# Graph network kernel: rounds of twelve blocks, a later and steady stream of first-step sums, and another order in the last step

**Profile.** One profiled execution on the slowest core, in us unless ns is written; L12 is line 12 of the kernel. 1 busy time (PEld: TensorE's weight loads), 2 busy tenths in 40 slices (PEclk: granted clock), 3 DMA queues, 4 the chain that ended last, 5 costly groups with the idle time before them and its releaser, 6 DMA issues.

```text
span 681.0 us, 8401 instructions
## 1 busy us (share of the span) xinstructions
PE 610.7 (90%) x3365; PEld 312.7 (46%) x3365; DVE 323.9 (48%) x618; ACT 215.2 (32%) x393; POOL 17.0 (3%) x35
## 2 busy tenths in 40 slices
PE   0166888888889999999999999999999999999994
PEld 0143555545555445444455444454444454444452
DVE  5769899999993573022223022224022224022224
ACT  0646556666653542111112121112112212021111
POOL 3500000000000000000000000000000000000000
PEclk9989699999999999999999999999999999999997
DMA  5207767866866022000013000004000005300001
GB/s 147 57 13 132 140 123 139 133 129 127 145 129 114 10 39 49 1 0 1 0 30 67 0 0 0 0 15 81 0 0 0 0 2 84 106 1 15 17 16 51
DMA packets 124158, 36.02 MB, mean 53 GB/s; under 512 B 115707, under 2 KB 122906, under 8 KB 124124
## 3 DMA queue, kind: packets, MB, share of 16 engines
q1 hardware_dynamic: 123404, 33.94, 26.1%
q0 software_dynamic: 720, 1.61, 0.9%
HBM read 5.28 MB, written 1.60 MB: 10 GB/s over the span
## 4 chain that ended last, share of the span: by engine, by line
PE 69%; DVE 25%; ACT 2%; DMA 2%; SPq 1%; issue 0%; ACTq 0%
PE ps L972 39%; DVE adj L561 21%; PE ps L935 4%; PE ps L942 4%; PE ps L938 4%; PE ps L936 4%; PE ps L941 4%; PE ps L939 4%; PE ps L875 3%; ACT adj L695 1%; PE ps L891 1%; DMA adj<-in_x_dram 1%; DVE work L561 1%; DVE adj L459 1%; PE ps L867 1%; DVE adj L505 1%
## 5 line engine op out<-in xcount | busy, mean ns | idle before, releaser
L972 PE MATMUL ps<-adj,msgs 126*128 126x504 f16 (+2 forms) x1400 | 270.0, 352 | 0.0
L972 PEld LDWEIGHTS ps<-adj,msgs 126*128 126x128 f16 (+1 forms) x1400 | 126.9, 98 | 143.9 <-issue 12.8
L601 DVE SCALAR_TENSOR_TENSOR work<-ps,cols,work 128x504 f32<-128x504 f32 (+1 forms) x35 | 23.9, 682 | 288.6 <-ACT work L757 288.6
L561 DVE TENSOR_TENSOR adj<-work,adj 128x1536 f16<-128x1536 f16 (+3 forms) x253 | 151.2, 674 | 1.8 <-PE ps L867 1.8
L741 ACT ACTIVATE msgs<-ps 128x450 f16<-128x450 f32 x174 | 93.8, 546 | 69.6 <-PE ps L867 66.3
L767 ACT ACTIVATE work<-ps,cols 128x504 f32<-128x504 f32 (+1 forms) x28 | 17.7, 634 | 286.3 <-PE ps L942 255.1
L867 PE MATMUL ps<-adj 128*128 128x150 f16 x1006 | 84.4, 224 | 26.6 <-DVE adj L561 20.7
L867 PEld LDWEIGHTS ps<-adj 128*128 128x128 f16 x1006 | 64.6, 100 | 78.6 <-DVE adj L561 55.7
L891 PE MATMUL ps<-adj,msgs 126*128 126x504 f16 x288 | 84.4, 380 | 0.6 <-DMA msgs<-adj 0.6
L607 DVE TENSOR_TENSOR work<-hT,work 128x504 f32<-128x504 f32 (+1 forms) x35 | 21.8, 624 | 28.8 <-ACT work L761 28.8
L875 PE MATMUL ps<-hT,WmT 128*128 128x504 f32 (+1 forms) x70 | 34.1, 570 | 0.0
(11 more groups left out here) (119 smaller groups left out, 329.7 us busy)
## 6 DMA issues: line engine op xcount, KB each, us to landing
msgs<-in_x_dram SPq DMA_DIRECT2D x1, 1512.0 KB
out_dram<-msgs SPq DMA_DIRECT2D x6, 252.0 KB
msgs<-msgs SPq DMA_TRANSPOSE x28, 3.2
adj<-msgs SPq DMA_TRANSPOSE x25, 5.6
adj<-in_L_gnn_W_ih_dram SPq DMA_DIRECT2D x1, 192.0 KB, 3.8
adj<-in_L_gnn_W_hh_dram SPq DMA_DIRECT2D x1, 192.0 KB, 4.7
adj<-in_dst_dram,adj POOLq DMA_INDIRECT x10, 2.7
msgs<-adj SPq DMA_TRANSPOSE x7, 3.5
```

Source lines behind the costliest of these rows:

```text
L561: ins = nc.vector.tensor_tensor(slot[q][:, at:at + rows * width].rearrange("p (t j d) -> p t j d", t=rows, d=2), key.broadcast_to(shape), ...
L972: last = nc.tensor.matmul(bank[:, 0:w], msgs[0:ROWS[k], mpart(0, k, part):mpart(0, k, part) + H], adj[0:ROWS[k], k * RS + TW * j:k * RS + ...
```

**Old kernel.**

| what | value |
|---|---|
| time, median of 3 runs | 683.27 us (682.53 to 684.71) |
| the profiled execution's own time | 682.8 us |
| its span | 681.0 us |
| PE busy | 610.7 us, 90% |
| DVE busy | 323.9 us, 48% |
| ACT busy | 215.2 us, 32% |
| chain that ended last | PE 69%, DVE 25%, ACT 2%, DMA 2% |
| largest lines of the chain | PE L972 39%, DVE L561 21% |

**Computes.**

```python
h = jnp.maximum(_layernorm(x, axis=-1), 0.0)
def step(h, _):
    messages = h[col] @ W_msg.T + b_msg
    agg = jax.ops.segment_sum(messages, row, num_segments=num_nodes)   # row = src, col = dst (sorted)
    gi = agg @ W_ih.T + b_ih
    gh = h @ W_hh.T + b_hh
    r = sigmoid(i_r + h_r); z = sigmoid(i_z + h_z); n = tanh(i_n + r * h_n)   # thirds of gi and gh
    return (1.0 - z) * n + z * h
x + (step applied 5 times to h)
```

**Change tried.** Blocks up to 456 are compared in 38 rounds of twelve, the other 65 in rounds of six (the last has five), each kind with two slots of its own. First messages are made after every third batch in place of every second. The first step's sums start at batch 30 in place of 21, two per batch without a fixed pause, and wait for the message transposes one group at a time. In the last step the order around tiles 5 and 6 (counted from 0) is another on TensorE, ScalarE and VectorE. The cut diff:

```diff
@@ sizes
-    NQ = (NBAT + 1) // 2
-    QCOUNT = [sum(COUNT[2 * q:2 * q + 2]) for q in range(NQ)]
...
-    H0_BEFORE = {0: (0, 1), 1: (2, 3, 4), 2: (5, 6)}
+    H0_BEFORE = {0: (0,), 1: (1, 2), 2: (3, 4), 3: (5, 6)}
...
+    BIG, SMALL = 4 * BATCH, 2 * BATCH
+    NBIG = PER * SLOT_AT * BATCH // BIG + 2
+    ROUND = [(BIG * q, BIG) for q in range(NBIG)]
+    ROUND += [(b, min(SMALL, NB - b)) for b in range(BIG * NBIG, NB, SMALL)]
+    NQ = len(ROUND)
...
+    LO_AFTER = {2: (0,), 3: (1, 2), 4: (3,), 5: (4,), 6: (5, 6)}
+    COUNT_AFTER, FLAG_AFTER = 0, 5
+    SUMS_FROM, LEAD, QUOTA = 30, 14, 2
...
-        slot = [held if q % 2 == 0 else ahead if q < Q0 else keys[:, 0:SLOT] for q in range(NQ)]
+        slot = [big[q % 2] if q < NBIG else (spent, held)[(q - NBIG) % 2] for q in range(NQ)]
@@ sync
-                if k == NCH - LATE:
-                    sp.wait_ge(blocks_done, 2 * Q0)
@@ vector: onehots, and what follows a round
-                    v.wait_ge(blocks_done, 2 * q - 2)
-                n, b0 = QCOUNT[q], 2 * BATCH * q
+                    v.wait_ge(blocks_done, BATCHES[q - 2])
+                b0, n = ROUND[q]
...
-                if q == 1:
+                if q == COUNT_AFTER:
                     count_found()
-                if 2 <= q < NT + 2:
-                    lo_part(q - 2, q - 2, init_bank[q - 2], featT0)
-                if q == NT + 2:
+                for j in LO_AFTER.get(q, ()):
+                    lo_part(j, j, init_bank[j], featT0)
+                if q == FLAG_AFTER:
@@ vector: last step
                         if last:
-                            if j >= 1:
+                            if 1 <= j < NT - 1:
                                 add_x(j - 1)
+                            if j == NT - 2:
+                                add_x(j)
@@ scalar
-                if b % 2 == 1 and b < 2 * NT:
-                    j = b // 2
+                if b % 3 == 0 and 3 <= b < 3 * NT + 3:
+                    j = b // 3 - 1
                     hi_part(j, j, init_bank[j], featT0)
...
-                        if j < NT - 1:
+                        if j < (NT - 2 if last else NT - 1):
                             evac(g0 + j + 1, WIDTH[j + 1], psAgg[(j + 1) % 2])
                         gates(g0 + j, WIDTH[j])
+                        if last and j == NT - 2:
+                            evac(g0 + j + 1, WIDTH[j + 1], psAgg[(j + 1) % 2])
@@ tensor: batches, messages and sums
+            SUMS = [(k, part, j) for k in range(NCH - HELD) for part in range(2) for j in range(EARLY)]
...
+            def early_sum(k, part, j):
+
+                if part == 0 and j == 0:
+                    if k % TQ == 0:
+                        pe.wait_ge(msg_turned[k // TQ], 16)
+                    turned(k)
...
             for b in range(NBAT):
                 count_blocks(b)
-                if b < 2 * NT and b % 2 == 0:
-                    first_messages(b // 2)
+                if b % 3 == 2 and b < 3 * NT:
+                    first_messages(b // 3)
...
-                if i == 0:
-                    if k == 0:
-                        for j in range(NT):
-                            pe.wait_ge(msg_turned[j], 16)
-                        pe.wait_ge(flag_ready, 1)
-                    turned(k)
-                if i < 6:
-                    sum_chunk(k, EARLY_SUMS[2 * i:2 * i + 2])
+                if b == SUMS_FROM:
+                    pe.wait_ge(flag_ready, 1)
+                    pe.wait_ge(msg_lo, NT)
+                for _ in range(QUOTA if b >= SUMS_FROM else 0):
+                    if summed < len(SUMS) and b >= PER * (SUMS[summed][0] + 1) + LEAD:
+                        early_sum(*SUMS[summed])
+                        summed += 1
@@ tensor: steps
-                    for j in range(NT):
-                        if j < NT - 1:
-                            if j >= 1:
-                                pe.wait_ge(aggT_ready, past(g0 + j))
-                            aggregate(j + 1, 12 if j == 0 else 0, NCH)
-                        if last or j < NT - 1:
-                            gru(g0 + j, j)
-                        if 1 <= j < NT - 1:
+                    for j in range(NT - 1):
+                        if j >= 1:
+                            pe.wait_ge(aggT_ready, past(g0 + j))
+                        ahead = 12 if last and j == NT - 2 else NCH
+                        aggregate(j + 1, 12 if j == 0 else 0, ahead)
+                        gru(g0 + j, j)
+                        if j >= 1:
                             pe.wait_ge(h_ready, past(g0 + j))
...
-                for j in range(NT - 2, NT):
-                    pe.wait_ge(h_ready, past(NT * (STEPS - 1) + j + 1))
-                    pe.wait_ge(out_added, j)
-                    out_transpose(j)
+                aggregate(NT - 1, 12, NCH)
+                pe.wait_ge(h_ready, past(STEPS * NT - 1))
+                pe.wait_ge(out_added, NT - 2)
+                out_transpose(NT - 2)
+                gru(STEPS * NT - 1, NT - 1)
+                pe.wait_ge(h_ready, past(STEPS * NT))
+                pe.wait_ge(out_added, NT - 1)
+                out_transpose(NT - 1)
```

More of the change, by code:

```diff
@@ L59, in gnn_gated_recurrent_kernel @@
     LASTBAT = [min(PER * (k + 1), NBAT) - 1 for k in range(NCH)]
-    NQ = (NBAT + 1) // 2
-    QCOUNT = [sum(COUNT[2 * q:2 * q + 2]) for q in range(NQ)]
     SW = (BLK * HB, (BLK - LOW1) * HB)
-    AT_S0 = 2 * BATCH * NS * P
-    AT_S1 = AT_S0 + 2 * BATCH * SW[0]
-    SLOT = AT_S1 + 2 * BATCH * SW[1]
     CBANK = (4, 5)
-    LATE = 2
     HELD = 1
-    H0_BEFORE = {0: (0, 1), 1: (2, 3, 4), 2: (5, 6)}
+    H0_BEFORE = {0: (0,), 1: (1, 2), 2: (3, 4), 3: (5, 6)}
     H0_AT = 16
-    Q0 = 80
-    LAG = 3
+    SLOT_AT = 21
+    BIG, SMALL = 4 * BATCH, 2 * BATCH
[3 more added lines that the diff above has]
+    NQ = len(ROUND)
+    BATCHES = [(b0 + n + BATCH - 1) // BATCH for b0, n in ROUND]
+    ROUND_OF = [q for q, (_, n) in enumerate(ROUND) for _ in range((n + BATCH - 1) // BATCH)]
+    LAST = NQ - 1
+    PER_BLOCK = NS * P + SW[0] + SW[1]
+    LO_AFTER = {2: (0,), 3: (1, 2), 4: (3,), 5: (4,), 6: (5, 6)}
+    COUNT_AFTER, FLAG_AFTER = 0, 5
+    SUMS_FROM, LEAD, QUOTA = 30, 14, 2
     EARLY = 6
     HELD_MSGS = 5
-    assert QCOUNT[-1] < 2 * BATCH and KC == GRP * BLK and GRP == PER * BATCH and BATCH * SW[0] <= 512
-    assert 2 * Q0 <= PER * (NCH - LATE) + 6 and SLOT <= 2 * BATCH * (Q0 - 2) * 2 * NS * 2
+    assert KC == GRP * BLK and GRP == PER * BATCH and BATCH * SW[0] <= 512 and len(ROUND_OF) == NBAT
+    assert ROUND[-1][1] < SMALL and BIG * NBIG // BATCH < PER * (SLOT_AT + 1)
     ET = E // 125
@@ L151, in gnn_gated_recurrent_kernel @@
         iota = adj[:, NCH * RS - SW[0]:NCH * RS]
-        held = adj[:, (NCH - 1) * RS:(NCH - 1) * RS + SLOT]
-        ahead = adj[:, (NCH - 2) * RS:(NCH - 2) * RS + SLOT]
-        slot = [held if q % 2 == 0 else ahead if q < Q0 else keys[:, 0:SLOT] for q in range(NQ)]
-        assert SLOT + SW[0] <= RS and 2 * RS <= NCH * 2 * H
+        big = [adj[:, SLOT_AT * RS + i * BIG * PER_BLOCK:SLOT_AT * RS + (i + 1) * BIG * PER_BLOCK] for i in range(2)]
+        held = adj[:, (NCH - 1) * RS:(NCH - 1) * RS + SMALL * PER_BLOCK]
+        spent = keys[:, 0:SMALL * PER_BLOCK]
+        slot = [big[q % 2] if q < NBIG else (spent, held)[(q - NBIG) % 2] for q in range(NQ)]
+        assert SLOT_AT * RS + 2 * BIG * PER_BLOCK + SW[0] <= NCH * RS and SMALL * PER_BLOCK + SW[0] <= RS
+        assert NBIG % 2 == 0 and SMALL * PER_BLOCK <= BIG * NBIG * NS * 4 and 2 * RS <= NCH * 2 * H
+        AT_S0 = [(BIG if q < NBIG else SMALL) * NS * P for q in range(NQ)]
+        AT_S1 = [at + (BIG if q < NBIG else SMALL) * SW[0] for q, at in enumerate(AT_S0)]
         featT0 = [adj[:, H0_AT * RS + 2 * TQ * P * j:H0_AT * RS + 2 * (TQ * j + len(CHUNKS[j])) * P] for j in range(NT)]
@@ L569, in onehots @@
                 if q >= 2:
-                    v.wait_ge(blocks_done, 2 * q - 2)
-                n, b0 = QCOUNT[q], 2 * BATCH * q
+                    v.wait_ge(blocks_done, BATCHES[q - 2])
+                b0, n = ROUND[q]
                 of = keys5[:, b0:b0 + n]
                 compare(q, 0, n * NS, P, of[:, :, :, 1:2, :].rearrange("p b s w d -> p (b s) w d"), 0)
-                compare(q, AT_S0, n, SW[0], of[:, :, 0, 0:1, :], 0)
-                if q < NQ - 1:
-                    compare(q, AT_S1, n, SW[1], of[:, :, 1, 0:1, :], LOW1 * HB, last=True)
-                else:
-                    compare(q, AT_S1, n - 1, SW[1], of[:, 0:n - 1, 1, 0:1, :], LOW1 * HB)
-                    compare(q, AT_S1 + (n - 1) * SW[1], 1, SW[0], of[:, n - 1:n, 1, 0:1, :], 0, last=True)
+                compare(q, AT_S0[q], n, SW[0], of[:, :, 0, 0:1, :], 0)
+                if q < LAST:
+                    compare(q, AT_S1[q], n, SW[1], of[:, :, 1, 0:1, :], LOW1 * HB, last=True)
+                else:
+                    compare(q, AT_S1[q], n - 1, SW[1], of[:, 0:n - 1, 1, 0:1, :], LOW1 * HB)
```

(43 more changed lines are left out.)

**Estimate beforehand.** VectorE, making one-hot tiles, was taken to bound the kernel until about 210 us, TensorE the later steps. Terms -8.1 - 1.8 + 0.9 + 0.5 - 1.2 = -9.7 us, from 683.3 to 673.5 us, range 671.0 to 677.0.

**Outcome.** New time over old: 0.9921, so faster.

The changed kernel took 678.12 us (median of 4 runs, 677.53 to 678.59) against 683.31 us before (4 runs, 682.53 to 684.71): ratio 0.9921, 95% interval 0.9903 to 0.9939. That is 5.2 us less where 9.7 were forecast, and outside the forecast's range of 671.0 to 677.0 us.

The account below looks back on a forecast made before the run.

Parts of the forecast that it names:

- The main cause of the gain: Comparisons on VectorE: 87 rounds become 49, each merged pair saving 0.21 us of fixed cost, minus 8.1 us in all.
- what the larger rounds would cost in waits: New costs on VectorE: plus 0.9 us where rounds shrink and plus 0.5 us for sums starting at a half clock.
- where rounds shrink: At the change to six-block rounds VectorE wants a slot after 1.8 us, TensorE finishes there after 2.6: plus 0.9 us.
- a half clock: First step's sums on TensorE start at a half clock: plus 0.5 us, an estimate.
- A wait that was to vanish: VectorE's idle time near 77 us, put down to TensorE awaiting all message transposes at batch 21: minus 1.8 us.
- The last step: Tile 5's sigmoid ahead of tile 6's eviction: 2.4 us gained, half given back at tile 6's gates, minus 1.2 us.
- The strongest way to no gain: TensorE falls behind in large rounds, 0.92 us a batch: 9.3 us lost, 683 us; within 0.3% was given 0.05.

**Why the prediction was right in direction and wrong in size.**

**The main cause of the gain was named rightly.** VectorE bounds the first 210 us, and each comparison has a fixed cost beyond its columns. Doubling the round saves 0.20 us per merged pair (two rounds of 1.789 us against one of 3.38), 7.5 us for 38 pairs. With rounds of six put back and all else kept the kernel took 685.07 us instead of 678.12, more than the 683.3 us of before, so the larger rounds are the whole gain, and the rest of the change by itself cost about 1.8 us (interval 0.9 to 3.3). The forecast had 8.1 us, from 0.213 us a pair; the measured 0.198 us makes 0.6 us less.

That is 66 ns for each comparison saved. The Trainium skill, in "Vector Engine (DVE) Microarchitecture Reference", section "Measured stream behaviour on trn2", puts the fixed cost of a built-in operation at about 75 ns after queue overlap, measured on 32-bit streams. The 66 ns of these fp16 comparisons come near it.

**The step that failed: what the larger rounds would cost in waits.** The forecast took off VectorE's 1.8 us of idle time and added 1.4 us of new waits: 0.9 us where rounds shrink, 0.5 us for a half clock. VectorE idled 4.2 us, so this term was 2.8 us too small. Its six waits were 1.08 us where rounds shrink, near the forecast's 0.9 (whose own working, 2.6 less 1.8 us, gives 0.8); 0.56 us at 100.68 us and 0.38 us at 182.18 us behind transposes, at full clock; 1.20 and 0.59 us at the start of the sums, where a late transpose and a half clock met; and 0.35 us near 60 us, behind a pair of message products that took 2.01 us at the lower clock.

The transposes are a resource that the forecast did not put a time on. ScalarE stages a chunk in one of two buffers, and may start on one when the transpose of the chunk two before has landed. That took 5.6 to 7.4 us, before and after. Two things put it on the path:

- The pace. Seven batches, one chunk, took 3.5 x 1.789 = 6.26 us of comparisons before and 7/4 x 3.38 = 5.92 us now, so the slack over the usual 5.6 us went from 0.7 to 0.3 us. Behind 90 us, ScalarE waited 6.1 us for transposes, against 2.7 us before and 2.3 us with rounds of six put back.
- The late start. The first message was transposed at 60.6 us in place of 55.4 us, and the first chunk, behind it on the same queue, at 62.0 us in place of 58.2 us. This does not hang on the pace alone: with rounds of six put back, which have the pace of before, ScalarE still waited 6.5 us for transposes ahead of 84 us (5.5 us in the changed kernel), and VectorE idled 2.1 us between 69 and 73.3 us with the first chunk's transpose in the chain ahead of it.

A third staging buffer for the first 20 chunks brought ScalarE's waits on transposes from 11.6 to 1.8 us and the kernel to 675.77 us, 2.35 us less. VectorE's idle time fell to 2.7 us. A second trace of the same counting with two buffers had 3.3 us and not 4.2, so the buffers are 0.6 to 1.5 us of it by the traces; what else the 2.35 us hold is not shown. Left with the third buffer were 1.08 us where rounds shrink, 0.80 us near 60 us, 0.45 us at the start of the sums and 0.34 us at chunk 20, where two buffers are back.

**A wait that was to vanish was misread.** The forecast put VectorE's 1.8 us of idle time (1.6 and 0.2 us) down to TensorE's wait for all message transposes. In the trace of before TensorE waited 0.57 us for them, and then its batches with two sums took 1.46 us each, at a granted clock of 0.50 (1.2 of 2.4 GHz) from 70 to 78 us:

```profile
74.36 1.00 PE L891 MATMUL ps<-adj,msgs 126*128 126x504 f16 x2 [0.57 <-DMA msgs<-adj]
75.15 0.83 PE L867 MATMUL ps<-adj 128*128 128x150 f16 x6
...
76.61 0.83 PE L867 MATMUL ps<-adj 128*128 128x150 f16 x6
```

The sums of the changed kernel began in the same way, at 1.46 us a batch from 84 us on. The later start moved this part of the wait and did not remove it.

**The half clock was foreseen and undersized.** The forecast's 0.5 us for sums that start at a half clock was an estimate from no row. TensorE was busy for a third of the time from 74 to 76 us and waited for ScalarE otherwise; its granted clock then fell to 1.2 GHz (0.50 of 2.4) from 78 to 86 us, just as the sums began. Stretches of the changed kernel (PE, PEld, DVE, ACT and POOL busy, then the granted clock, DMA share, GB/s):

```profile
74.00:76.00 2.00, 0.65 (x9) 0.33 (x6) 2.00 (x2) 0.42 (x2) 0.00 (x0) 1.00 1.15 155
...
78.00:80.00 2.00, 1.61 (x14) 1.16 (x12) 2.00 (x2) 1.57 (x4) 0.00 (x0) 0.50 1.14 216
...
84.00:86.00 2.00, 2.00 (x13) 1.24 (x12) 0.80 (x2) 0.67 (x2) 0.00 (x0) 0.50 1.05 200
```

With the third buffer the clock was as low from 80 to 84 us, and the wait there was 0.45 us instead of 1.20 + 0.59. With the last step's order of before put back and two buffers, no transpose was late there, the clock stayed at 0.50 until 86 us, and the waits were 0.45 + 0.72. So of the changed kernel's 1.79 us about 0.5 to 1.2 go with the clock and the rest with the transpose; a kernel with the clock held up and the transposes late wasn't tried. By the Trainium skill's "TensorE: Matmul & The Clock Gate", section "What's actually happening", the lower level is the default and activity lifts it. These rows agree: TensorE was busy throughout from 84 us, and its granted clock was 1.00 from 88 us.

**The last step: the gain was seen, the loss undersized.** The forecast was 2.4 us gained by tile 5's gates and half given back, 1.2 us net. Tile 5's new state did come 2.3 us earlier against the rest of the trace, but 2.1 us were given back: the order is worth 0.2 us (with the old order put back, the stretch from tile 4's first gate operation to the last output addition took 15.59 us against 15.40). Tile 6's six products stood behind tile 5's transpose, which waits for tile 5's gates and tile 4's output addition, and TensorE, idle for 3.25 us by then, made most of them at the lower clock (0.77 granted from 667 to 669 us, then 0.50). The forecast had tile 6's gates wait for tile 5's output addition instead; that addition was over by 668.7 us, and VectorE then idled 0.83 us until 669.55 us for a product of TensorE. With the products put ahead the stretch took 13.09 us and the kernel 676.49 us, 1.6 us less than the changed kernel.

**The strongest way to no gain did not occur.** The forecast's rival was a TensorE too slow for twelve-block rounds, at 0.92 us a batch. Once the clock was up a batch took 0.76 us, and with the third buffer VectorE ran 28 rounds without a gap.

The account: forecast -9.7 us (which leads to 673.6 us, 0.1 above the figure it gave); 0.6 less from the fixed costs, 2.8 more of waits and 1.0 less from the last step make -5.3 us, and -5.2 was measured. That the two agree so closely is partly luck, as VectorE's idle time differed by 0.9 us between traces of the same counting.

**What to carry to other kernels.**

When the bounding engine gets faster, every buffer behind it is asked to turn over sooner: before summing the gain, set the new period against the longest, not the usual, latency of each transfer that frees a buffer. Here 0.3 us of slack over the usual transpose was no slack over the 7.4 us of some. Look too at what goes ahead of such a transfer on its queue: a small one that comes late holds it up at any pace. In the tail of a kernel, an instruction queue in order makes what waits block what is ready: issue the products whose inputs are there ahead of a transpose that waits for another engine.

**What the runs showed of the hardware.**

- The chunk transpose, 25 times the same shape on one queue, took mostly 5.6 us from issue to landing but up to 7.4 us. In the changed kernel's chain the long ones are issued at 75.46, 89.74, 131.15 and 172.86 us. What makes them long wasn't tried.
- The busy times of an fp16 comparison lie on one line from 600 to 3072 columns: 463, 619, 777, 949, 1090 and 1752 ns are 0.52 ns a column and 0.15 us. In a stream of them without gaps a part of this overlaps the next one, and 66 ns beyond the columns remain (rounds of 1.789 and 3.38 us).
- TensorE's batch of counts with two sums took 1.46 us at a granted clock of 0.50 and 0.76 us at 1.00.
- The work ahead of the comparisons, the same code in every kernel, ended up to 1.3 us apart in six traces (44.78 to 46.06 us), so a difference of spans below that needs the stretches to be set side by side.
